# A transformer forward pass on one core: normalisation offsets and scales move from GpSimd to ScalarE, four diagonal buffers, scan weights split by VectorE, text first in the embedding

## The chip, the cores and the metric

The kernel runs on one core of a Trainium2 chip. The metric is device time in microseconds of one execution. Engines are named as in the profile: PE is TensorE, DVE is VectorE, ACT is ScalarE, POOL is GpSimd, SP is SyncE, which issues most DMAs. Times of day ("at 382.79") count from the start of the profiled span.

## The reference

The model has four layers over a batch of 4 sequences of 549 tokens (37 of an image, 512 of a text) with 256 features. All of it is float32. The parts that the change touches are these:

```
def _layernorm(x, gamma, beta, eps):            # also without gamma and beta
    mu = mean(x, -1); var = mean((x - mu)**2, -1)
    return (x - mu) * rsqrt(var + eps) * gamma + beta

h = concat(image_tokens(x), text_block(x_txt))  # embedding rows + position table, attention, relu ffn, 2 layer norms
h = h + L0_attn(layernorm(h))                   # delta rule; ends with a layer norm that has gamma and beta
h = h + L0_ffn(layernorm(h))                    # selected experts
h = h + L1_attn(layernorm(h))                   # its own layer norm (gamma, beta) on the normalised h, then a gated scan
h = h + L1_ffn(layernorm(h));  h = h + L2_attn(layernorm(h));  h = h + L2_ffn(layernorm(h))
h = h + L3_attn(layernorm(h))                   # its own rms norm (scale only) on the normalised h
h = h + L3_ffn(layernorm(h))
```

## The kernel before

The activations lie in SBUF with features on the partitions (two halves of 128) and the 2196 tokens along the free axis. The program is a row of blocks; each block has one instruction list for each engine, written out by hand and ordered by semaphores, and a block begins when all engines have left the one before. Every engine runs its list in order, so what stands behind a waiting instruction waits too.

**Normalisation.** `LayerNorm` (L117) is used for ten of them. It works in chunks: 6 of 366 tokens, or 4 of 512 in the two of the text block. For a chunk, PE multiplies by a matrix of 1/256 and so puts the mean on all partitions (L158); DVE subtracts it from both halves in one instruction (L260); ACT squares (L233); POOL adds the two halves (L196); PE sums over partitions to get a variance per token (L168); ACT takes the root (L242), DVE the reciprocal (L266); POOL multiplies the identity by these values and so lays them out as diagonal blocks (L206, the tile `diag`); PE spreads the diagonal over all partitions by a product (L173), and DVE multiplies by it (L280). Each engine's list is a loop over i with the later steps of older chunks inside: for instance, DVE's turn i holds the subtraction of chunk i, the reciprocal of chunk i-3 and the product of chunk i-4; ACT's turn i holds the square of chunk i and the root of chunk i-3.

Three variants matter. With gamma and beta (`tn` and `to` of the text block, `dno` at the end of the first attention), POOL multiplies and adds per partition, once for each half, after the product (`affine`, L217); in POOL's list this is turn i-6, behind the diagonals. `dno` has `add_to` too: DVE adds the result to `h` in a loop behind all its other work (L285). With `second` (`s1n` ahead of the scan, `a3n` ahead of the last attention) a chunk gets two spread products: a second root (L240), a second diagonal laid out by ACT (L250), a product with PE, the scale by gamma on DVE (L274, two instructions), and after it the first spread product and DVE's product. In `s1n` POOL then adds beta (L224). The diagonals have two buffers: POOL waits, before it lays out chunk n, for the spread product of chunk n-2 (`if n >= 2: pool.wait_ge(self.spread, n - 1)`), and ACT does the like for the second diagonal.

`s1n` also prepares the weights of the scan (`ScanWeights`): four matrices of 128 x 2048 are loaded, ACT rounds each to a high part (L1673), behind its part of the normalisation; POOL subtracts to get the low part for matrices 0 and 2 (L1679), DVE for 1 and 3 (L1685), each behind its own part of the normalisation.

**Embedding.** `embed` (L3267) looks up 2048 text rows and projects the image patches. SP issues the token numbers, then the position table, the patches, the patch weights and two small loads (all counted by `landed`), then 15 loads of text weights. POOL issues 16 indirect DMAs that fetch the rows, four for each sequence, and after them computes the low parts of the text weights (L3209, L3216). PE first multiplies the patches (L3359), then the text biases (L3223, once all text weights have landed), then transposes the rows (L3370). DVE finishes the image, adds the position table to the rows of each of the four sequences (L3348) and, after all four, copies the 16 transposed tiles out of PSUM (L3351).

Of the kernel before, what the change touches and what calls it, by code (L numbers as in the profile page):

```python
# [21 lines left out]
P = 128  # L22
# [94 lines left out]
class LayerNorm:  # L117

    def __init__(self, sc, tag, src, out, g, ps, gamma=None, beta=None, chunks=CH, width=CN, final=None,
# [10 lines left out]
        self.diag = sc.sb(tag + "_diag", [P, 2, self.sets, width])  # L130
# [22 lines left out]
    def tensor(self, nc, pe):  # L153
# [18 lines left out]
        def spread(i, n):  # L172
            return mm_(self.ps[:, i, 0:self.w], self.avg[0:r, :], self.diag[0:r, i % 2, n, :], start=True, stop=True)  # L173
# [17 lines left out]
    def gpsimd(self, nc, pool, landed=()):  # L191
        r = self.tile
        for i in range(self.n + 6):
# [5 lines left out]
            if 0 <= n < self.n:  # L199
                pool.wait_ge(self.rstd_ready, n + 1)  # L200
                if n >= 2:
                    pool.wait_ge(self.spread, n - 1)
                to = self.diag[0:r, n % 2, 0, :].rearrange("p (t q) -> p t q", q=r)
# [22 lines left out]
    def scalar(self, nc, act):  # L226
# [3 lines left out]
        for i in range(self.n + (3 if self.second is None else 4)):  # L230
# [14 lines left out]
            if self.second is not None and n >= 0:  # L245
                act.wait_ge(self.rstd_ready, n + 1)
                if n >= 2:
                    act.wait_ge(self.spread_2, n - 1)
                for t in range(self.tiles):
                    last = ac.activation(self.diag[0:r, n % 2, 1, t * r:(t + 1) * r], self.ident[0:r, 0:r],  # L250
                                         ACT.Identity, scale=self.rstd[0:r, n, 1, t:t + 1])
                last.then_inc(self.laid_out_2, 1)

    def vector(self, nc, dve, landed=()):
        ve = nc.vector
        r = self.tile
        for i in range(self.n + 5):
# [24 lines left out]
        if self.add_to is not None:  # L282
            for n in range(self.n):
# [4338 lines left out]
```

## Time and profile before

| | us |
|---|---|
| median of 3 runs (lowest, highest) | 2802.45 (2800.17, 2806.13) |
| the profiled execution | 2800.31 |
| its span, first to last instruction | 2798.5 |
| PE busy | 2334.9 (83% of the span) |
| DVE, ACT, POOL busy | 1268.4, 824.7, 665.2 |
| normalisations with gamma and beta: `tn`, `to`, `dno` (start of the block to start of the next) | 25.1, 26.7, 35.0 |
| normalisations with a second scale: `s1n`, `a3n` | 58.6, 37.9 |
| embedding (first load to start of the next block) | 38.9 |

In the rows, a line of the timeline is: start, duration, engine, line of the kernel, operation, written tile <- read tiles, shapes, count, and in brackets the engine's idle time before it and what ended it. A line that stands for several instructions has their count and the time from the first start to the last end. A row of groups ends with the total busy time, the mean of one, and the idle time of the engine before them. PEclk is the granted clock of PE, where 1.00 is 2.4 GHz and 0.50 is 1.2 GHz.

### The profile page before, as it was taken

Reading aid. Unit: us, or ns where it says so; the run is one execution under the profiler, and the core shown is the slowest. Engines: PE = TensorE matmul, PEld = TensorE weight load, DVE = VectorE, ACT = ScalarE, POOL = GpSimd, SP = SyncE. Lnnn points to the kernel's source line nnn. Section 1 sums busy time; section 2 is a strip of 40 time slices with the busy share of each in tenths; the row PEclk is TensorE's granted clock in tenths of the full one; section 3 lists DMA queues with packets and bytes.
Section 4 is the critical chain, followed back from the end, with each engine's and each line's share of the span. In section 5 each row is a group of like instructions: output and inputs, shape, how many; then the busy total and the mean of one; then the engine's idle time right before and its main releaser. Section 6 shows DMA issues by size and latency. Waiting matters only on the chain. (4 is left out here: it accounts for less than half of the span.)

```text
span 2798.5 us, 33454 instructions
## 1 busy us (share of the span) xinstructions
PE 2334.9 (83%) x12418; PEld 1578.3 (56%) x12418; DVE 1268.4 (45%) x2278; ACT 824.7 (29%) x1614; POOL 665.2 (24%) x809
## 2 busy tenths in 40 slices
PE   4999889777776778599978966899988897699995
PEld 3444334445554556499866744555544675466664
DVE  4777620365553466476343233444423553422222
ACT  1555512132231322443133422322314222122221
POOL 4011020333332334532102742000011100122222
PEclk7999989878888688699978977999978997699998
DMA  3000000020000312100030240000000004411113
GB/s 80 1 1 1 1 30 0 15 14 1 1 1 1 89 36 58 50 1 1 1 119 18 95 112 16 1 1 1 1 11 25 1 1 144 163 33 33 35 29 108
DMA packets 48983, 93.01 MB, mean 33 GB/s; under 512 B 17938, under 2 KB 33310, under 8 KB 47040
## 3 DMA queue, kind: packets, MB, share of 16 engines
q1 hardware_dynamic: 30120, 55.52, 6.2%
q0 software_dynamic: 15456, 26.42, 3.9%
q10 hardware_dynamic: 3256, 9.00, 1.1%
q8 instruction: 102, 1.67, 0.3%
q14 instruction: 49, 0.40, 0.0%
HBM read 68.13 MB, written 22.78 MB: 32 GB/s over the span
## 5 line engine op out<-in xcount | busy, mean ns | idle before, releaser
L652 PE MATMUL m_ps<-m_w,m_xt 128*128 (+1 forms) x744 | 293.9, 536 | 0.4 <-issue 0.4
L1009 DVE TENSOR_TENSOR m_hid<-m_act_g,m_ps 128x229 f32<-128x229 f32 (+1 forms) x168 | 64.6, 384 | 365.8 <-ACT m_act_g L822 365.8
L652 PEld LDWEIGHTS m_ps<-m_w,m_xt 128*128 128x128 f32 (+1 forms) x744 | 134.8, 192 | 102.0 <-issue 86.6
L686 PE MATMUL m_ps<-m_w,m_ht 114*128 (+2 forms) x744 | 179.0, 381 | 2.1 <-ACT m_y L843 1.5
L3087 DVE TENSOR_REDUCE ta_mx<-ta_ps_s 128x2 f32<-128x1024 f32 x128 | 150.7, 1219 | 48.1 <-PE ta_ps_s L2930 48.0
L1807 PE MATMUL sb_ps<-sb_uh,s_abc 128*128 128x276 f32 x768 | 152.9, 296 | 5.9 <-POOL sb_ul L1913 5.9
L759 POOL DMA_INDIRECT s_y<-m_y,m_slot x84 | 83.0, 989 | 292.0 <-ACT m_y L843 292.0
L3045 ACT ACTIVATE ta_pt<-ta_ps_s 128x1024 f32<-128x1024 f32 x128 | 124.6, 1023 | 67.4 <-PE ta_ps_s L2946 66.7
L686 PEld LDWEIGHTS m_ps<-m_w,m_ht 114*128 114x128 f32 (+2 forms) x744 | 133.0, 190 | 18.4 <-issue 3.4
L1807 PEld LDWEIGHTS sb_ps<-sb_uh,s_abc 128*128 128x128 f32 x768 | 124.7, 192 | 7.2 <-POOL sb_ul L1913 3.9
L822 ACT ACTIVATE m_act_g<-m_ps 128x229 f32<-128x229 f32 (+2 forms) x186 | 65.5, 352 | 194.3 <-PE m_ps L652 194.3
L1807 PE MATMUL sb_ps<-sb_ul,s_abc 128*128 128x276 f32 x384 | 113.0, 294 | 0.0
L741 POOL DMA_INDIRECT m_xg<-s_rows,m_token x84 | 81.2, 966 | 93.9 <-DVE m_token L1002 68.8
L843 ACT ACTIVATE m_y<-m_ps,m_gate 128x256 f32<-128x256 f32 x84 | 39.7, 473 | 155.0 <-PE m_ps L686 155.0
L2593 ACT ACTIVATE q2s_pt<-q2s_ps_s 37x1024 f32<-37x1024 f32 (+1 forms) x64 | 58.6, 915 | 89.0 <-PE q2s_ps_s L2369 82.6
L2643 DVE TENSOR_REDUCE q2s_mx<-q2s_ps_s 128x2 f32<-128x330 f32 (+1 forms) x64 | 56.5, 882 | 61.1 <-PE q2s_ps_s L2369 58.5
L2296 POOL TENSOR_TENSOR q2s_ctx<-q2s_part 128x512 f32<-128x512 f32 x8 | 10.1, 1267 | 291.0 <-DVE q2s_part L2687 291.0
L2357 PE MATMUL q2s_ps_t<-g_xn,q_wq 128*96 128x512 f32 x128 | 63.8, 621 | 16.3 <-DVE q2s_qs L2668 12.6
L1807 PEld LDWEIGHTS sb_ps<-sb_ul,s_abc 128*128 128x128 f32 x384 | 74.1, 193 | 0.1
L672 PEld LDWEIGHTS m_ps<-g_ident,m_hid 128*115 128x115 f32 (+2 forms) x372 | 48.4, 162 | 42.3 <-issue 19.7
L2965 PE MATMUL ta_ps_o<-ta_pt,ta_v 128*32 128x512 f32 x512 | 69.0, 612 | 1.8 <-ACT ta_pt L3045 1.1
L1887 ACT ACTIVATE sb_abc<-sb_ps,s_vec 128x552 f32<-128x552 f32 x48 | 34.0, 720 | 120.1 <-PE sb_ps L1807 120.1
(756 smaller groups left out, 5155.6 us busy)
## 6 DMA issues: line engine op xcount, KB each, us to landing
m_w<-in_m_w SPq DMA_DIRECT2D x8, 2144.0 KB, 8.9
m_w<-in_m_w SPq DMA_DIRECT2D x1, 5120.0 KB, 20.8
f_w<-in_f_w SPq DMA_DIRECT2D x27, 128.0 KB
tx_w<-in_L_txt_w SPq DMA_DIRECT2D x2, 1024.0 KB
s_rows<-f_rows SPq DMA_DIRECT2D x2, 1008.0 KB
s_extra<-f_zero SPq DMA_DIRECT2D x1, 2016.0 KB
s_rows<-m_rows ACTq DMA_DIRECT2D x6, 336.0 KB
s_rows<-g_xn ACTq DMA_DIRECT2D x6, 336.0 KB
```

What stands on the lines that cost most here:

```text
L652: mm = nc.tensor.matmul(ps[0:n, u_bank(q, c), 0:2 * (f1 - f0)], xt[q % 2][:, k, 0:n], both[:, :, k, f0:f1], start=(k == 0), stop=(k == KD ...
L686: mm = nc.tensor.matmul(ps[0:n, Y_BANK, 0:D], ht[q % 2][0:FT[f], f, 0:n], of[0:FT[f], f * D:(f + 1) * D], start=(f == 0), stop=(f == NF - 1))
L741: nc.gpsimd.indirect_dma_start(xg[j % X_RING][:], None, dram["s_rows"], bass.IndirectOffsetOnAxis(ap=routes.token[:, j:j + 1], axis=0)).th ...
L759: nc.gpsimd.indirect_dma_start(dram["s_y"], bass.IndirectOffsetOnAxis(ap=routes.slot[:, j:j + 1], axis=0), y[j % RING][:], None).then_inc( ...
L822: nc.scalar.activation(act_to[0:n, f0:f1], ps[0:n, u_bank(q, c), 0:f1 - f0], ACT.Silu).then_inc(silu_done, 1)
L1009: v.tensor_tensor(hid[q % 2][:, f0:f1], act_g[q % len(act_g)][:, f0:f1], ps[:, u_bank(q, c), f1 - f0:2 * (f1 - f0)], ALU.mult).then_inc(hi ...
L1807: mm = mm_(o[:, c], w.abc[part][:, n, k, m * P:(m + 1) * P], x[:, k, c * N:(c + 1) * N], start=(k == 0 and i == 0), stop=(k == KI - 1 and ...
L2357: mm = mm_(ps_t[0:96], w.wq[:, k, h, :], src[:, k, b * S + I:(b + 1) * S], start=(k == 0), stop=(k == KD - 1))
L2593: ac.activation(pt[0:rows, i % 4, :, 0:n], slot("P", i)[0:rows, :, 0:n], ACT.Exp, scale=SCALE).then_inc(act_took, 1)
L2965: mm = mm_(ps_o[32 * h:32 * h + 32, :], v_of(gr, b, t, h), pt[:, m % 3, h, :], start=(t == 0), stop=(t == NTL - 1), skip_group_check=True)
L3045: ac.activation(pt[:, i % 3, 2 * pair:2 * pair + 2, :], slot(("P", i, pair)), ACT.Exp, scale=0.25).then_inc(act_took, 1)
L3087: ve.tensor_reduce(mx[:, s % 2, t, 2 * pair:2 * pair + 2], slot(("M", m, pair)), AX_X, ALU.max).then_inc(dve_took, 1)
```

## The change

`affine` moves from POOL's list to ACT's, at ACT's turn i-5 behind the root and the second diagonal of that turn; it becomes an activation with a per-partition scale and bias. The wait for the loads of gamma and beta moves along with it. The diagonals have four buffers. The additions of `dno` stand in DVE's loop at turn i-7. POOL computes the low part of scan weight 0 only, DVE of 1, 2 and 3. In the embedding SP issues the position table and the text weights ahead of the image's loads; DVE adds positions and copies out tiles sequence by sequence, and finishes the image last; PE transposes the rows first, with five buffers in place of six, takes the text biases before the last sequence, and multiplies the patches last.

```diff
@@ class LayerNorm
+    DIAGS = 4
-        self.diag = sc.sb(tag + "_diag", [P, 2, self.sets, width])
+        self.diag = sc.sb(tag + "_diag", [P, self.DIAGS, self.sets, width])
-            return mm_(self.ps[:, i, 0:self.w], self.avg[0:r, :], self.diag[0:r, i % 2, n, :], start=True, stop=True)
+            return mm_(self.ps[:, i, 0:self.w], self.avg[0:r, :], self.diag[0:r, i % self.DIAGS, n, :], start=True, stop=True)
@@ gpsimd
-        for i in range(self.n + 6):
+        for i in range(self.n + 3):
...
-                if n >= 2:
-                    pool.wait_ge(self.spread, n - 1)
+                if n >= self.DIAGS:
+                    pool.wait_ge(self.spread, n - self.DIAGS + 1)
...
-            n = i - 6
-            if n >= 0:
-                self.affine(nc, pool, n, landed)
@@ affine
-    def affine(self, nc, pool, n, landed):
+    def affine(self, nc, act, n, landed):
         if self.gamma is not None:
             for sem, value in landed if n == 0 else ():
-                pool.wait_ge(sem, value)
-            pool.wait_ge(self.scaled, n + 1)
+                act.wait_ge(sem, value)
+            act.wait_ge(self.scaled, n + 1)
             for k in range(KD):
-                last = nc.gpsimd.tensor_scalar(self.final(k, n), self.at(self.out, k, n), self.gamma[:, k:k + 1],
-                                               self.beta[:, k:k + 1], ALU.mult, ALU.add)
+                last = nc.scalar.activation(self.final(k, n), self.at(self.out, k, n), ACT.Identity,
+                                            scale=self.gamma[:, k:k + 1], bias=self.beta[:, k:k + 1])
             last.then_inc(self.normed, 1)
         if self.second is not None and self.second[3] is not None:
-            pool.wait_ge(self.scaled_2, n + 1)
+            act.wait_ge(self.scaled_2, n + 1)
             for k in range(KD):
                 to = self.at(self.second[0], k, n)
-                nc.gpsimd.tensor_scalar(to, to, self.second[3][:, k:k + 1], None, ALU.add)
+                nc.scalar.activation(to, to, ACT.Identity, bias=self.second[3][:, k:k + 1])
@@ scalar
-        for i in range(self.n + (3 if self.second is None else 4)):
+        for i in range(self.n + 5):
...
+            if i >= 5:
+                self.affine(nc, act, i - 5, landed)
@@ vector
-        for i in range(self.n + 5):
+        for i in range(self.n + 7):
...
-        if self.add_to is not None:
-            for n in range(self.n):
-                dve.wait_ge(self.normed, n + 1)
-                ve.tensor_tensor(self.all(self.add_to, n), self.all(self.add_to, n), self.all(self.out, n), ALU.add)
+            n = i - 7
+            if self.add_to is not None and n >= 0:
+                self.add(nc, dve, n)
@@ ScanWeights
     def gpsimd(self, pool, which):
-        for n in which[::2]:
+        for n in which[:1]:
...
     def vector(self, dve, which):
-        for n in which[1::2]:
+        for n in which[1:]:
@@ embed
             sp.dma_start(idx[:], dram["x_txt"]).then_inc(idx_landed, 16)
-            for a, b in ((pos, "c_pos_txt"), (patches, "patches"), (w, "L0_tok_W"), (vec, "tok_vec"),
-                         (pos_img, "L0_tok_pos_embedding")):
+            sp.dma_start(pos[:], dram["c_pos_txt"]).then_inc(pos_landed, 16)
+            w_text.load(sp)
+            for a, b in ((patches, "patches"), (w, "L0_tok_W"), (vec, "tok_vec"), (pos_img, "L0_tok_pos_embedding")):
                 sp.dma_start(a[:], dram[b]).then_inc(landed, 16)
-            w_text.load(sp)
...
+            place_rows(0)
+            for b in range(NB):
+                if b + 1 < NB:
+                    place_rows(b + 1)
+                copy_turned(b)
+            place_images()
 
         @block.tensor
         def _(pe):
-            pe.wait_ge(landed, 16 * 5)
+            def turn_rows(b):
+                pe.wait_ge(placed, b + 1)
+                for t in range(b * TT, (b + 1) * TT):
+                    if t >= 5:
+                        pe.wait_ge(copied, t - 4)
+                    for k in range(KD):
+                        mm = nc.tensor.transpose(ps[:, t % 5, k * P:(k + 1) * P], rows[:, t, k * P:(k + 1) * P],
+                                                 g.ident[:])
+                    mm.then_inc(turned, 1)
+
+            for b in range(NB):
+                if b == NB - 1:
+                    w_text.tensor(pe, ps[:, 5])
+                turn_rows(b)
+            pe.wait_ge(landed, 16 * 4)
             for m in range(KD):
                 for k in range(KP):
                     mm = nc.tensor.matmul(ps_i[:, m, 0:N_P], w[:, k, m * P:(m + 1) * P], patches[:, k, :], ...)
             mm.then_inc(img_ready, 1)
```

## Rows read from the trace of the kernel before

**Rows 1.** Timeline of `tn`, its end

```profile
378.67 1.22 DVE L280 TENSOR_TENSOR tx_xt<-tx_xt,tn_ps 128x1024 f32<-128x1024 f32 x1 [4.58 <-PE tn_ps L173]
...
381.52 0.17 DVE L266 RECIPROCAL tn_ln_rstd<-tn_ln_rstd 128x4 f32<-128x4 f32 x1
...
382.79 6.01 POOL L217 TENSOR_SCALAR tx_xt<-tx_xt,tx_vec 128x512 f32<-128x512 f32 x8
...
384.97 1.22 DVE L280 TENSOR_TENSOR tx_xt<-tx_xt,tn_ps 128x1024 f32<-128x1024 f32 x1 [0.49 <-PE tn_ps L173]
```

**Rows 2.** Groups of ACT over the whole span, shapes apart

```profile
L3038 ACT ACTIVATE ta_kh<-ta_ps_t,tw_bias,tw_rows 128x512 fp32r<-128x512 f32 x16 | 12.4, 778 | 22.5 <-PE ta_ps_t L2903 22.5
...
L2050 ACT ACTIVATE t_x<-t_ps,t_bias 128x366 f32 x12 | 6.1, 562 | 0.6 <-PE t_ps L2034 0.5
```

**Rows 3.** Timeline of `to`, its end

```profile
523.95 6.01 POOL L217 TENSOR_SCALAR g_h<-tx_xt,tx_vec 128x512 f32<-128x512 f32 x8
...
525.18 1.22 DVE L280 TENSOR_TENSOR tx_xt<-tx_xt,to_ps 128x1024 f32<-128x1024 f32 x1 [0.48 <-PE to_ps L173]
```

**Rows 4.** Timeline of `dno`, its end

```profile
918.96 8.68 POOL L217 TENSOR_SCALAR g_xn<-g_xn,dn_vec 128x366 f32<-128x366 f32 x8
...
920.65 0.92 DVE L280 TENSOR_TENSOR g_xn<-g_xn,dno_ps 128x732 f32<-128x732 f32 x1 [1.12 <-PE dno_ps L173]
...
927.67 0.92 DVE L285 TENSOR_TENSOR g_h<-g_h,g_xn 128x732 f32<-128x732 f32 x1 [1.11 <-POOL g_xn L217]
```

**Rows 5.** Groups of POOL from 894 to 1172, shapes apart: the diagonals

```profile
L206 POOL TENSOR_TENSOR s1n_ln_diag<-g_ident,s1n_ln_rstd 122x366 f32<-122x366 f32 x6 | 4.8, 798 | 8.8 <-PE s1n_ps L173 7.9 <-DVE s1n_ln_rstd L266 0.9
...
L206 POOL TENSOR_TENSOR dno_ln_diag<-g_ident,dno_ln_rstd 122x366 f32<-122x366 f32 x6 | 4.8, 797 | 3.6 <-DVE dno_ln_rstd L266 3.6
```

**Rows 6.** Timeline of `a3n`

```profile
2127.48 1.28 ACT L229 ACT_TABLE_LOAD   x1 [2.02 <-PEq L94]
...
2148.71 2.81 PE L173 MATMUL a3n_ps<-a3n_ln_diag,g_avg 122*128 122x366 f32 x4
2148.79 0.97 ACT L250 ACTIVATE a3n_ln_diag<-g_ident,a3n_ln_rstd 122x122 f32<-122x122 f32 x3 [2.94 <-DVE a3n_ln_rstd L266]
...
2150.34 1.10 DVE L274 SCALAR_TENSOR_TENSOR a_x<-g_xn,a_vec,a3n_ps 128x366 f32<-128x366 f32 x2 [1.58 <-PE a3n_ps L173]
...
...
2164.21 0.92 DVE L280 TENSOR_TENSOR g_xn<-g_xn,a3n_ps 128x732 f32<-128x732 f32 x1 [0.31 <-PE a3n_ps L173]
```

**Rows 7.** Timeline of `s1n`, its end

```profile
1138.33 2.81 PE L173 MATMUL s1n_ps<-s1n_ln_diag,g_avg 122*128 122x366 f32 x4
...
1148.71 5.50 ACT L1673 CAST s_abc<-s1m_raw 128x2048 fp32r<-128x2048 f32 x3
...
1154.69 4.64 DVE L1685 TENSOR_TENSOR s_abc<-s1m_raw,s_abc 128x2048 fp32r<-128x2048 f32 x2
1162.65 4.49 POOL L1679 TENSOR_TENSOR s_w_in<-s1m_raw_in,s_w_in 128x2048 fp32r<-128x2048 f32 x1
1167.11 4.49 POOL L1679 TENSOR_TENSOR s_abc<-s1m_raw,s_abc 128x2048 fp32r<-128x2048 f32 x1
```

**Rows 8.** The embedding's timeline

```profile
11.80 5.60 PE L3359 MATMUL em_ps_i<-em_patches,em_w 128*128 128x144 f32 x24 [11.80 <-DMA em_pos_img<-in_L_tok_pos_embedding]
...
25.57 1.86 PE L3223 MATMUL em_ps<-em_raw_bias,em_twice 128*128 128x2 f32 x8 [8.18 <-DMA tw_wo<-in_ta_wo]
...
29.48 5.83 DVE L3348 TENSOR_TENSOR em_rows<-em_rows,em_pos 128x1024 f32<-128x1024 f32 x1 [4.60 <-DMA em_rows<-in_L_txt_emb,em_idx]
...
32.52 1.69 POOL L3216 TENSOR_TENSOR tw_wv_low<-em_raw_v,tw_wv 128x128 fp32r<-128x128 f32 x4
...
36.36 5.38 DVE L3351 COPY tx_xt<-em_ps 128x256 f32<-128x256 f32 x16
```

**Rows 9.** One line of the embedding: DVE's position adds (durations in ns, lowest/median/highest)

```profile
L3348 DVE TENSOR_TENSOR em_rows<-em_rows,em_pos x4: 1212/1222/5826, 18.2 to 35.2; 128x1024 f32<-128x1024 f32 x4
```

**Rows 10.** Busy time by stretch (us): PE, PEld, DVE, ACT, POOL, PE clock, DMA share, GB/s

```profile
40.00:42.00 2.00, 1.09 (x7) 0.85 (x5) 1.74 (x6) 0.00 (x0) 0.00 (x0) 0.85 0.00 0
```

More of the change, by code:

```diff
@@ L244, in scalar @@
             n = i - 4
-            if self.second is not None and n >= 0:
+            if self.second is not None and 0 <= n < self.n:
                 act.wait_ge(self.rstd_ready, n + 1)
-                if n >= 2:
-                    act.wait_ge(self.spread_2, n - 1)
+                if n >= self.DIAGS:
+                    act.wait_ge(self.spread_2, n - self.DIAGS + 1)
                 for t in range(self.tiles):
-                    last = ac.activation(self.diag[0:r, n % 2, 1, t * r:(t + 1) * r], self.ident[0:r, 0:r],
+                    last = ac.activation(self.diag[0:r, n % self.DIAGS, 1, t * r:(t + 1) * r], self.ident[0:r, 0:r],
                                          ACT.Identity, scale=self.rstd[0:r, n, 1, t:t + 1])
                 last.then_inc(self.laid_out_2, 1)
+            if i >= 5:
+                self.affine(nc, act, i - 5, landed)
     def vector(self, nc, dve, landed=()):
@@ L1631, in _ @@
         def _(pool):
-            ln.gpsimd(nc, pool, [(landed, 16 * len(loads))] if loads else [])
+            ln.gpsimd(nc, pool)
             if weights is not None:
@@ L1637, in _ @@
         def _(act):
-            ln.scalar(nc, act)
+            ln.scalar(nc, act, [(landed, 16 * len(loads))] if loads else [])
             if weights is not None:
@@ L3333, in _, with place_rows @@
             w_text.clear(v)
[L3334 to L3335 removed]
+            dve.wait_ge(pos_landed, 16)
             img = g.h[:].rearrange("p k (b s) -> p k b s", s=S)
[L3337 to L3345 removed]
+            def place_rows(b):
                 dve.wait_ge(gathered[b], 16 * TT)
@@ L3348, in _, with copy_turned @@
                 v.tensor_tensor(r, r, pos[:], ALU.add).then_inc(placed, 1)
-            for t in range(T):
-                dve.wait_ge(turned, t + 1)
-                v.tensor_copy(xt[:, :, t * P:(t + 1) * P],
-                              ps[:, t % 6, 0:D].rearrange("p (k n) -> p k n", k=KD)).then_inc(copied, 1)
+            def copy_turned(b):
+                for t in range(b * TT, (b + 1) * TT):
+                    dve.wait_ge(turned, t + 1)
+                    v.tensor_copy(xt[:, :, t * P:(t + 1) * P],
+                                  ps[:, t % 5, 0:D].rearrange("p (k n) -> p k n", k=KD)).then_inc(copied, 1)
@@ new lines, in place_images @@
+            def place_images():
+                dve.wait_ge(landed, 16 * 4)
+                dve.wait_ge(img_ready, 1)
+                for k in range(KD):
+                    pk = pos_img[:, k, :].rearrange("p (a s) -> p a s", a=1)
+                    v.scalar_tensor_tensor(img[:, k, :, 1:S_IMG],
+                                           ps_i[:, k, 0:N_P].rearrange("p (b s) -> p b s", b=NB), vec[:, 0, k:k + 1],
+                                           pk[:, :, 1:S_IMG].to_broadcast([P, NB, S_IMG - 1]), ALU.add, ALU.add)
+                    v.tensor_tensor(img[:, k, :, 0:1].rearrange("p b a -> p (b a)"),
+                                    vec[:, 1, k:k + 1].to_broadcast([P, NB]), pos_img[:, k, 0:1].to_broadcast([P, NB]),
+                                    ALU.add).then_inc(img_done, 1)
@@ L3361, in _ @@
             mm.then_inc(img_ready, 1)
-            w_text.tensor(pe, ps[:, 5])
-            for t in range(T):
-                pe.wait_ge(placed, t // TT + 1)
-                if t == 5:
-                    pe.wait_ge(w_text.bias_done, 3)
-                if t >= 6:
-                    pe.wait_ge(copied, t - 5)
-                for k in range(KD):
-                    mm = nc.tensor.transpose(ps[:, t % 6, k * P:(k + 1) * P], rows[:, t, k * P:(k + 1) * P],
-                                             g.ident[:])
-                mm.then_inc(turned, 1)
     return w_text
```

26 lines of the change are left out of this document (11 added, 15 removed).

## The prediction
> **What bounds the kernel now.** I read the busy table first: PE is busy for most of the span, but in the long middle stages, which the change leaves alone. Then I took the timeline of each block that the change touches and looked at one thing: which instruction ends last, since the next block starts only when all engines have left. The answers differ. In `tn`, `to` and `dno` the end is POOL's row of gamma/beta operations, which start when DVE's products are nearly over [rows 1, 3, 4]; in `s1n` it is POOL too, with two subtractions of 4.49 us each while all others stand idle [rows 7]; in `a3n` it is DVE's last product, in step with PE [rows 6]. In the embedding it is DVE's copies, after a late position add [rows 8]. PE clock matters only where PE paces: there two spread products take 2.81 us in `a3n` [rows 6].
>
> **`tn`.** Before: POOL's eight operations run from 382.79 to 388.80, though DVE's last product ended at 384.97 + 1.22 = 386.19 [rows 1]. Removed: those 6.01 us. Added on ACT: two activations per chunk. None with scale and bias from SBUF to SBUF at 512 columns is shown; the nearest are 778 ns (512 columns, scale and bias, from PSUM) and 562 ns (366 columns, bias) [rows 2]. I take 0.72 us, with 0.6 and 0.78 as ends, and a pair at 1.35 since neighbours overlap by some 0.1. The last pair starts at 386.2 and ends at 387.55: gain 388.80 - 387.55 = 1.25 us. It is less than the row removed because the last pair stays exposed.
>
> The added wait: ACT's wait for chunk 0's product stands ahead of the root of chunk 3. The product ends at 378.67 + 1.22 = 379.89, the pair at 381.25, the root (0.26) at about 381.45; DVE wants it for the reciprocal at 381.52, behind another product [rows 1]. That fits by a tenth. Ends: +0.3 to +1.5 us gained.
>
> **`to`.** The same shape: POOL ended at 523.95 + 6.01 = 529.96, DVE's last product at 526.40, so ACT ends at 527.75 [rows 3]. Gain 2.2 (ends 1.2 and 2.5).
>
> **`dno`.** Before: POOL until 918.96 + 8.68 = 927.64, then the last addition until 928.59 [rows 4]. After: ACT needs some 1.1 us a chunk (2 x 0.56 [rows 2]) and follows DVE's products closely. DVE does the additions of chunks 0 and 1 in gaps in which it waited for PE; four remain behind the last product, which ends at 921.57: 921.57 + 4 x 0.92 = 925.25 [rows 4]. Gain 3.3, ends 2.4 and 4.5 (an addition more, or two fewer, behind the product).
>
> **Four diagonals.** POOL's idle time before a diagonal names PE's spread product for 7.9 us in `s1n`, but in `dno` only DVE's reciprocal [rows 5]. So two buffers bind only where there are two scales, and the edit is worth nothing in the plain normalisations: DVE's reciprocal covers it. In `a3n`, PE starts the pair of spreads for chunks 2 and 1 at 2148.71, 2.81 us for two; less the drain, that is 1.22 each; DVE starts on one 1.63 after its beginning [rows 6]. With the diagonal of chunk 3 no longer waiting, four spreads go back to back at 2148.7, 2149.9, 2151.2 and 2152.4. Late next is the reciprocal of chunk 4, behind DVE's product of chunk 1 (2150.34 + 1.10 + 0.92 = 2152.4), then 0.97 of ACT's diagonal: the fifth spread starts at 2153.8, the following at 2155.0, 2156.2 (chunk 5's second scale) and 2157.4. Chunk 5's scale is done at 2156.2 + 1.63 + 1.10 = 2158.95, its last spread gives DVE work at 2158.95 + 1.63 = 2160.6, before at 2164.21 [rows 6]. Gain 3.6, ends 2 (one loop more through the reciprocal) and 4.5.
>
> **`s1n`.** The same steps stand 1010.38 us earlier (1138.33 against 2148.71 [rows 6, 7]); chunk 5's second scale is done at 1148.6. ACT adds its pair, 1.1, until 1149.7 and only then starts the four roundings, 5.50/3 = 1.83 each: high parts at 1151.5, 1153.3, 1155.2, 1157.0. (Before, ACT had them from 1146.9: it starts 2.8 later.) POOL subtracts weight 0 from 1151.5 for 4.49, until 1156.0. DVE has three subtractions, 4.64/2 = 2.32 each [rows 7]. If they ran freely from 1153.3, they would end at 1160.3. But the embedding's row speaks against that: DVE's add, with both inputs in SBUF like the subtraction, took 5.83 us beside POOL's subtractions where it takes 1.22 alone, and ended 1.1 after POOL's last one (35.31 and 34.21) [rows 8, 9]. So I let DVE start at 1156.0: 1156.0 + 3 x 2.32 = 1162.95. Before, POOL ended at 1167.11 + 4.49 = 1171.60. Gain 8.65, ends 6.5 and 11.3.
>
> By the Trainium skill (SBUF — State Buffer, "Who interferes with whom"), a VectorE instruction with two SBUF inputs and a GpSimd instruction that reads SBUF exclude each other for a whole instruction, and the one that comes second waits. By that rule the block ends at 1162.95, and without it at 1160.3; the embedding's add is what the rule says, but there DVE waited through a whole run of POOL instructions, not one.
>
> **The embedding.** SP's reordering moves bytes, but the number of loads and row fetches stays, and POOL issues the fetches one after another as before. So I leave the arrival of the third sequence's rows at 29.48, inside POOL's subtractions, and the add still ends at 35.31 [rows 8]. From there DVE has four copies (5.38/16 = 0.34 each, 1.35), the last add 1.22 (37.9), then eight copies; PE's bias products, 1.86, begin after the third sequence's transposes, about 37.0, so the last sequence turns from 38.9 to 40.6 (estimates, at the copies' pace and a little over). Then come 24 instructions for the patches, 5.60 us, which stood at 11.80 beside the row fetches: that cover is gone [rows 8]. DVE's finish of the image, about 1.1, is exposed behind them. At the pace shown, the block's work ends at 40.6 + 5.6 + 1.1 = 47.3; before, at 36.36 + 5.38 = 41.74. Loss 5.6. The granted clock was 0.85 in 40 to 42, mostly the level of 2.4 GHz, after PE had turned rows alongside the copies from 36.4 on [rows 8, 10]; if it is so here, where it turns rows from 35.3 on, the patches take half, and the loss is 2.9. I take 2.9, with -0.5 (rows of the third sequence land before POOL begins) and 5.6 as ends.
>
> **The sum.** 1.25 + 2.2 + 3.3 + 3.6 + 8.65 = 19.0 gained, 2.9 lost, net 16.1. The profiled execution took 2800.31 (span 2798.5 and 1.8 around it), so one like it takes 2784.2. That execution lies 2.1 under the median of the runs; moved by that, 2786. Upper ends together: 24.3 + 0.5 gained, 2777.7; lower ends: 12.4 - 5.6 = 6.8, 2795.7.
>
> **The rivals.**
> - *DVE is not held up* (POOL and DVE subtract side by side) and the embedding costs nothing: 2.65 + 2.9 more gained, 2780.5. For: the subtractions are few. Against: the 5.83 us add.
> - *ACT becomes the bound.* In each of the four normalisations its queue now holds a wait for DVE's product ahead of the root of a later chunk, and the slack in `tn` is 0.1 us. If the roots come late by one activation pair, a chunk's chain (reciprocal, diagonal, spread) slips by about 1.3 in each, 1.5 in `s1n`: 5.5 lost, 2791.5. For: the order in ACT's list. Against: in `dno` the roots have slack of 1 us or more.
> - *The move turns slower: table loads.* If an activation with scale and bias pointers and the root need different tables, ACT loads one at each switch, 1.28 us [rows 6]. In `tn`, `to` and `dno` there are 14 groups, so 28 switches, 36 us, nearly all on the path: 2786 + 36 = 2822. It decides from 13 exposed loads on. Against it: the scaled identity of the second diagonal already stands between roots, and its row names DVE, not a load, ahead of it [rows 6].
> - *Nothing is gained:* the embedding costs 5.6 and the split stays behind POOL, so that the rest sinks into the scatter of runs: 2798 to 2806.
>
> **Chances.** The forecast 0.66 (its own range 2782 to 2791), DVE free 0.15, ACT bound 0.11, table loads 0.03, nothing 0.05. Within 0.2%, 5.6 us, is what a measurement of this kernel can hardly tell from no change; faster by more than that means under 2796.8. The first three cases lie there: 0.91 after a little for their upper tails; same 0.06; slower 0.03. The range 2777 to 2796 holds the ends of the sum.
>
> **What would show it.** In `tn` and `to` ACT's pair follows DVE's last product by 1.35 us and POOL is silent there; in `dno` four additions stand behind the last product; in `a3n` no diagonal waits for PE; in `s1n` DVE's first subtraction lasts well over 2.4 us or starts late, and the block is 8 to 9 us shorter; in the embedding PE's patches come after 40 and the block is longer. Wrong would be: table loads between roots, a root that DVE waits for, an embedding no longer than before, or rows of the third sequence added before 27.

## The result, and the profile after

| | before | changed |
|---|---|---|
| median (lowest, highest), us | 2801.31 (2795.61, 2812.04), 8 runs | 2784.82 (2774.61, 2793.8), 8 runs |
| ratio, 95% interval | | 0.9936 [0.9915, 0.9957] |
| the profiled execution; its span | 2800.31; 2798.5 | 2784.87; 2783.1 |

The changed kernel is 0.64% faster; the forecast was 2786.0. By blocks, where a block lasts from the first write of one of its tiles to the first write of the next block's (for `a3n` to the end of its last spread product, 1.3 us before the next block's products):

| block | forecast gain | before | changed | gain |
|---|---|---|---|---|
| embedding | -2.9 | 37.60 | 39.55 | -1.95 |
| `tn` | 1.25 | 25.04 | 24.13 | 0.91 |
| `to` | 2.2 | 26.72 | 25.70 | 1.02 |
| `dno` | 3.3 | 35.00 | 32.62 | 2.38 |
| `s1n` | 8.65 | 58.61 | 48.58 | 10.03 |
| `a3n` | 3.6 | 36.69 | 31.28 | 5.41 |
| together | 16.1 | | | 17.80 |

The spans of these two executions differ by 15.4, so 2.4 us were lost in blocks that the change does not touch.

**`tn` and `to`.** From the kernel before, a product of `tn` and the first spread product of `to`:

```profile
380.38 1.22 DVE L280 TENSOR_TENSOR tx_xt<-tx_xt,tn_ps 128x1024 f32<-128x1024 f32 x1 [0.40 <-PE tn_ps L173]
...
518.08 3.42 PE L173 MATMUL to_ps<-to_ln_diag,g_avg 128*128 128x512 f32 x4
```

The ends of both in the timeline of the changed kernel, beside [rows 1, 3]:

```profile
380.58 1.52 ACT L216 ACTIVATE tx_xt<-tx_xt,tx_vec 128x512 f32<-128x512 f32 x2 [4.80 <-DVE tx_xt L281]
...
380.97 1.22 DVE L281 TENSOR_TENSOR tx_xt<-tx_xt,tn_ps 128x1024 f32<-128x1024 f32 x1 [0.40 <-PE tn_ps L175]
...
382.00 0.24 ACT L241 ACTIVATE tn_ln_rstd<-tn_ps,g_eps 128x4 f32<-128x4 f32 x1
...
382.28 0.18 DVE L267 RECIPROCAL tn_ln_rstd<-tn_ln_rstd 128x4 f32<-128x4 f32 x1
...
385.74 1.22 DVE L281 TENSOR_TENSOR tx_xt<-tx_xt,tn_ps 128x1024 f32<-128x1024 f32 x1 [0.67 <-PE tn_ps L175]
387.00 1.52 ACT L216 ACTIVATE tx_xt<-tx_xt,tx_vec 128x512 f32<-128x512 f32 x2 [0.37 <-DVE tx_xt L281]
...
516.14 3.40 PE L175 MATMUL to_ps<-to_ln_diag,g_avg 128*128 128x512 f32 x4
...
521.19 0.18 DVE L267 RECIPROCAL to_ln_rstd<-to_ln_rstd 128x4 f32<-128x4 f32 x1 [0.38 <-ACT to_ln_rstd L241]
...
522.54 2.08 PE L175 MATMUL to_ps<-to_ln_diag,g_avg 128*128 128x512 f32 x2 [0.70 <-POOL to_ln_diag L208]
...
525.91 1.52 ACT L216 ACTIVATE g_h<-tx_xt,tx_vec 128x512 f32<-128x512 f32 x2 [1.26 <-DVE tx_xt L281]
```

ACT's last pair stands right behind DVE's last product, and POOL is gone from the end. A pair takes 1.52, not 1.35. In `tn` the root of chunk 3 stands behind the first pair and ends at 382.24; DVE's reciprocal follows at 382.28, 1.31 behind the start of the product ahead of it, where before it was 1.14 (380.38 to 381.52 [rows 1]). So it comes 0.17 late there. In `to` DVE waits 0.38 for the root, and the last two spread products take 2.08.

**`dno`.** Its end:

```profile
914.94 0.92 DVE L281 TENSOR_TENSOR g_xn<-g_xn,dno_ps 128x732 f32<-128x732 f32 x1 [0.30 <-PE dno_ps L175]
915.78 3.40 DVE L289 TENSOR_TENSOR g_h<-g_h,g_xn 128x732 f32<-128x732 f32 x4
915.89 1.27 ACT L216 ACTIVATE g_xn<-g_xn,dn_vec 128x366 f32<-128x366 f32 x2 [0.78 <-DVE g_xn L281]
```

Exactly four additions stand behind the last product; before, the last one waited for POOL at 927.67 [rows 4]. POOL itself had been held up there: beside DVE's additions three of its eight instructions took 1.44, 2.06 and 2.05 us in place of 0.65, so 3.6 of the 8.68 were waiting. In the kernel before:

```profile
921.49 5.07 DVE L285 TENSOR_TENSOR g_h<-g_h,g_xn 128x732 f32<-128x732 f32 x5
...
L217 POOL TENSOR_SCALAR g_xn<-g_xn,dn_vec x12: 647/652/2055, 914.5 to 927.0; 128x366 f32<-128x366 f32 x12
```

**`a3n`.** PE in the changed kernel, from the first gap-free row to the next block:

```profile
2138.45 6.64 PE L175 MATMUL a3n_ps<-a3n_ln_diag,g_avg 122*128 122x366 f32 x12
2145.88 1.47 PE L175 MATMUL a3n_ps<-a3n_ln_diag,g_avg 122*128 122x366 f32 x4 [0.80 <-ACT a3n_ln_diag L249]
2147.93 0.88 PE L175 MATMUL a3n_ps<-a3n_ln_diag,g_avg 122*128 122x366 f32 x2 [0.58 <-DVE a_x L275]
2150.09 0.47 PE L3590 MATMUL a_ps<-a_x,a_w 128*128 128x275 f32 x1 [1.27 <-PEq L1614]
```

Where four instructions took 2.81 in [rows 6], twelve run in one row and the later four take 1.47. No gap names POOL's diagonal.

**`s1n`.** Its end, beside [rows 7], and below it DVE's subtractions as one line (shortest, median and longest in ns):

```profile
1138.93 1.88 ACT L1677 CAST s_w_in<-s1m_raw_in 128x2048 fp32r<-128x2048 f32 x1
1140.71 5.50 ACT L1677 CAST s_abc<-s1m_raw 128x2048 fp32r<-128x2048 f32 x3
1140.89 4.51 POOL L1683 TENSOR_TENSOR s_w_in<-s1m_raw_in,s_w_in 128x2048 fp32r<-128x2048 f32 x1 [5.25 <-ACT s_w_in L1677]
1142.64 9.31 DVE L1689 TENSOR_TENSOR s_abc<-s1m_raw,s_abc 128x2048 fp32r<-128x2048 f32 x3 [2.85 <-ACT s_abc L1677]
...
L1689 DVE TENSOR_TENSOR s_abc<-s1m_raw,s_abc x3: 2276/2277/4907, 1142.6 to 1149.7; 128x2048 fp32r<-128x2048 f32 x3
```

DVE's first subtraction lasts 4.91, the other two 2.28: it begins 1.75 behind POOL's and ends 1142.64 + 4.91 - (1140.89 + 4.51) = 2.15 behind its end.

**The embedding.** DVE, PE and POOL in the timeline, beside [rows 8]:

```profile
30.23 3.80 POOL L3212 TENSOR_TENSOR tw_wk_low<-em_raw_k,tw_wk 128x256 fp32r<-128x256 f32 x4
...
30.27 1.81 DVE L3346 TENSOR_TENSOR em_rows<-em_rows,em_pos 128x1024 f32<-128x1024 f32 x1 [3.62 <-DMA em_rows<-in_L_txt_emb,em_idx]
...
33.61 2.75 DVE L3346 TENSOR_TENSOR em_rows<-em_rows,em_pos 128x1024 f32<-128x1024 f32 x1 [0.21 <-DMA em_rows<-in_L_txt_emb,em_idx]
36.29 2.73 DVE L3351 COPY tx_xt<-em_ps 128x256 f32<-128x256 f32 x8
...
38.18 4.58 PE L3392 MATMUL em_ps_i<-em_patches,em_w 128*128 128x144 f32 x24
...
42.88 0.37 DVE L3359 SCALAR_TENSOR_TENSOR g_h<-em_ps_i,em_vec,em_pos_img 128x144 f32<-128x144 f32 x1 [3.87 <-PE em_ps_i L3392]
```

The copies are done at 39.02, 2.7 earlier than before; then the patches and the image stand alone until 43.67. The third sequence's add took 1.81 in place of 5.83.

**Where time was lost.** The first 20 us of the attention behind `a3n`, before and changed (busy time of PE, PEld, DVE, ACT and POOL, then the clock):

```profile
2165.40:2185.40 20.00, 12.95 (x52) 9.58 (x52) 14.10 (x13) 2.88 (x4) 13.66 (x10) 0.88 0.00 1
```

```profile
2150.05:2170.05 20.00, 14.37 (x52) 10.72 (x52) 12.70 (x13) 2.88 (x4) 13.18 (x10) 0.86 0.00 1
```

The same 52 products take PE 1.4 us longer. Behind `a3n` the attention lasts 1.4 longer as well (179.6 against 178.2), so of the 5.4 gained in `a3n` 4.0 are left. The other untouched blocks add up to 1.0 lost, with large terms of both signs: the delta rule behind `dnn` gained 4.3, the query stream of the third layer's attention (`q2s`) lost 6.6, the two normalisations `q2n` and `t2n` lost 1.8 and 2.6. These follow in the experiments.

### The profile page after: what moved, and what is told of

Read it like the earlier page. It is cut to its first block and busy times, and to the rows that moved or that the text cites. A ratio compares the mean times of both kernels' runs of the same rounds, so it can differ in the third digit from the quotient of the medians.

```text
span 2783.1 us, 33425 instructions
## 1 busy us (share of the span) xinstructions
PE 2331.4 (84%) x12418; PEld 1575.6 (57%) x12418; DVE 1268.1 (46%) x2279; ACT 849.8 (31%) x1654; POOL 622.1 (22%) x768
```

## The experiments

Theory: each normalisation loses the row that ended last, as worked out ahead; DVE and POOL exclude each other; the embedding loses by its exposed end; what differs elsewhere is the granted clock of the one execution. Rivals: DVE is not held up; ACT is the bound; four buffers change the plain normalisations. A kernel without an interval has one profiled execution, so it is read by blocks; where two executions of the same work differ, blocks are compared at like granted clocks.

**The embedding alone**, on the kernel before.

> The kernel before with the new embedding alone. Block lengths are from the first write of a block to that of the next. Theory (the embedding loses by its order, the image's product and DVE's finish of the image being exposed at its end): the embedding lasts 39.5 us as in the changed kernel, 2.0 more than before; PE's 24 instructions for the patches come after 38 us; s1n stays at 58.6, dno at 35.0, a3n at 37.9. Rival (the blocks far behind differ because the start was changed): q2n goes to 39.0, the scan's neighbour q2s to 336, t2n to 30.6. If these two blocks show other lengths again, they scatter from run to run.

```diff
 (kernel before) + the new embed(), SP waits at its end
```

Measured: embedding 36.66, with the patches at 35.37; `s1n` 58.57, `dno` 34.96. So it was 0.9 shorter than the 37.60 before, not 2.0 longer: a miss, and one execution is too few. Over all profiles of this work the new order gave 36.40, 36.66, 36.79, 37.02, 37.44, 38.05, 38.52, 39.41 and 39.55 (mean 37.76), the old order 35.32, 36.19 and 37.60 (mean 36.37). And `q2n` was 38.89, though this kernel has the old normalisations: the changed kernel's 39.00 is not the normalisations' doing, nor the new embedding's, since the kernel with the new split alone shows 39.12 below.

**Two diagonal buffers**, on the changed kernel.

> The changed kernel with two diagonal buffers in place of four. Theory (two buffers bind only where there are two scales): a3n is longer by 3.5 to 5.5 us, s1n by 3 to 4 of the 10.0 that it gained; tn, to, dnn, q2n, t2n and dno within 0.5 us of the changed kernel, but for the granted clock. Rival (four buffers cost the plain normalisations something): q2n goes back from 39.0 to 37.2 and t2n from 30.6 to 28.1.

```diff
-    DIAGS = 4
+    DIAGS = 2
```

Measured: `s1n` 51.73 (+3.15; from its first spread product to the next block 38.36 against 33.48, since its start was 1.7 shorter here, at a clock of 0.88 and not 0.73). `a3n` as a whole lasted 38.51 (+7.2), but its start, up to the first write of `a_x`, takes 12.8 to 16.8 by the clock; from there on it took 24.05 against 18.5 in the changed kernel: +5.5. POOL and PE in `a3n` of this kernel:

```profile
2150.77 0.80 POOL L208 TENSOR_TENSOR a3n_ln_diag<-g_ident,a3n_ln_rstd 122x366 f32<-122x366 f32 x1 [3.02 <-PE a3n_ps L175]
```

```profile
2147.81 2.81 PE L175 MATMUL a3n_ps<-a3n_ln_diag,g_avg 122*128 122x366 f32 x4
2151.62 2.81 PE L175 MATMUL a3n_ps<-a3n_ln_diag,g_avg 122*128 122x366 f32 x4 [1.00 <-POOL a3n_ln_diag L208]
```

POOL waits for PE's spread and PE for POOL's diagonal, 3.81 a turn. `q2n` (36.46) and `t2n` (26.36) are shorter than in the changed kernel, but four buffers show 36.45 and 26.36 too (the kernels below with all subtractions on DVE and with gamma and beta on POOL). So the buffers bind only where there are two scales. In `to`, 24.46 here, PE's last two spreads took 1.13 where the changed kernel had 2.08; no wait for a buffer shows there. The first 20 us of the attention behind `a3n` again:

```profile
2164.85:2184.85 20.00, 12.96 (x52) 9.58 (x53) 14.10 (x13) 2.88 (x4) 13.66 (x10) 0.89 0.00 1
```

With two buffers PE needs 12.96 for the 52 products, as in the kernel before. So the slower start there comes with the four buffers: all four profiles with two show 13.0, all ten with four 14.4. The attention as a whole took 178.2 to 178.5 with two and 179.6 in nine of the ten with four; in the tenth (the next kernel) it took 178.0 in spite of the slow start.

**Gamma and beta back on POOL**, the additions of `dno` still between the chunks.

> The changed kernel with gamma and beta (and the offset of s1n) back on GpSimd; the additions of dno stay between the chunks. Theory (the move to ACT is what shortens tn, to and dno): tn 25.0 (+0.9), to 26.7 (+1.0), dno 34 to 35 (+1.5 to +2.4); s1n 50 to 51 (+1.5 to +2.5, since POOL's weight subtraction then starts behind its offsets); a3n, which has an offset too or none, within 0.5. Rival (the additions between the chunks are what shortens dno): dno stays at 32.6 to 33.

```diff
-            if i >= 5:
-                self.affine(nc, act, i - 5, landed)     # ACT's list
+            if i >= 6:
+                self.affine(nc, pool, i - 6, landed)    # POOL's list, tensor_scalar as before
```

Measured: `tn` 25.23, `to` 26.47, `s1n` 52.03, `dno` 36.22; the last two are longer than expected, and `dno` longer than the 35.00 of the kernel before. POOL's last row in `dno`, and DVE's additions as a group:

```profile
918.18 7.94 POOL L218 TENSOR_SCALAR g_xn<-g_xn,dn_vec 128x366 f32<-128x366 f32 x8
```

```profile
L289 DVE TENSOR_TENSOR g_h<-g_h,g_xn 128x732 f32<-128x732 f32 x6 | 6.3, 1055 | 2.2 <-POOL g_xn L218 2.2
```

POOL's row is still the end, and the additions beside it hold both up: POOL needs 7.94 for eight where 0.65 each is its median, DVE 1055 ns for one where 912 is its time beside ACT. So the rival falls: the place of the additions alone gains nothing. (That it costs 1.2 does not follow: in the kernel before POOL's row was held up by the additions as well, 8.68, and the spread products ran at another clock; see the square below.)

**The new split alone**, on the kernel before.

> The kernel before with the new split of the scan weights alone: POOL subtracts weight 0, DVE weights 1, 2 and 3. Theory (POOL's second subtraction of 4.49 us is the end of s1n and nothing else is late there): s1n 54.1 us, 4.5 less than before. Rival (DVE waits for POOL, so its third subtraction takes the place of POOL's second): s1n 55 to 57. All other blocks as before; where dc, q2s, q2n or t2n differ from 335.0, 329.8, 37.2 and 28.1, that is scatter of the run.

```diff
-        for n in which[::2]:      # POOL
+        for n in which[:1]:
-        for n in which[1::2]:     # DVE
+        for n in which[1:]:
```

Measured: `s1n` 53.90, 4.7 less (forecast 4.5). The end of `s1n`:

```profile
1146.86 11.00 POOL L224 TENSOR_SCALAR s_xg<-s_xg,s_norm_b 128x366 f32<-128x366 f32 x5
...
1148.64 6.98 DVE L1685 TENSOR_TENSOR s_abc<-s1m_raw,s_abc 128x2048 fp32r<-128x2048 f32 x3
1157.84 4.49 POOL L1679 TENSOR_TENSOR s_w_in<-s1m_raw_in,s_w_in 128x2048 fp32r<-128x2048 f32 x1
```

Here POOL is the one that waits: five offsets of 1.21 (its median) need 11.00 beside DVE's three subtractions, one of them 4.89. The rest of the kernel, whose code is that of before, shows `q2n` 39.12, `q2s` 333.51 and `t2n` 26.36 against 37.20, 329.81 and 28.06.

**The old split**, on the changed kernel: POOL 0 and 2, DVE 1 and 3.

> The changed kernel with the old split of the scan weights: POOL subtracts weights 0 and 2, DVE 1 and 3. Theory (POOL and DVE exclude each other, so DVE's first subtraction ends only behind POOL's first one, 1145.40 in the changed kernel; then DVE 2.28, POOL 4.5, DVE 2.28 in some order): s1n 49 to 51.1 us, 0.5 to 2.5 longer than the 48.6 of the changed kernel. Rival (they work side by side): POOL's second one ends 9.0 after its first began, and s1n is 46.5, 2 us shorter.

Measured: `s1n` 50.50, +1.9. The two engines at its end:

```profile
1145.76 4.52 POOL L1683 TENSOR_TENSOR s_w_in<-s1m_raw_in,s_w_in 128x2048 fp32r<-128x2048 f32 x1 [5.27 <-ACT s_w_in L1677]
1147.51 11.41 DVE L1689 TENSOR_TENSOR s_abc<-s1m_raw,s_abc 128x2048 fp32r<-128x2048 f32 x2 [2.85 <-ACT s_abc L1677]
1150.24 6.54 POOL L1683 TENSOR_TENSOR s_abc<-s1m_raw,s_abc 128x2048 fp32r<-128x2048 f32 x1
...
L1689 DVE TENSOR_TENSOR s_abc<-s1m_raw,s_abc x2: 4914/5744/6575, 1147.5 to 1152.3; 128x2048 fp32r<-128x2048 f32 x2
```

They take turns: POOL until 1150.28, DVE until 1147.51 + 4.91 = 1152.42, POOL until 1156.78, DVE until 1158.92. Each end is the other's end plus one undisturbed subtraction (2.28 on DVE, 4.51 on POOL) less 0.15: 2.14, 4.36, 2.14. The rival (46.5) falls.

**All four subtractions on DVE**, none on POOL.

> The changed kernel with all four subtractions of the scan weights on DVE, none on POOL. Theory (POOL's one subtraction of 4.51 us holds DVE for 2.7 of the 4.91 that DVE's first one lasts): four of 2.28 from 1140.9 on end at 1150.0 where three ended at 1151.95; s1n 46.6 us, 2 shorter. Rival (DVE's first one is long for another reason, the roundings of ACT beside it for instance): s1n 49 to 51, since DVE has one more to do.

```diff
-        for n in which[:1]:       # POOL
+        for n in which[:0]:
-        for n in which[1:]:       # DVE
+        for n in which:
```

Measured: `s1n` 45.17. The end of it:

```profile
1135.91 1.88 ACT L1677 CAST s_w_in<-s1m_raw_in 128x2048 fp32r<-128x2048 f32 x1
...
1137.82 2.29 DVE L1689 TENSOR_TENSOR s_w_in<-s1m_raw_in,s_w_in 128x2048 fp32r<-128x2048 f32 x1 [1.05 <-ACT s_w_in L1677]
1140.03 6.68 DVE L1689 TENSOR_TENSOR s_abc<-s1m_raw,s_abc 128x2048 fp32r<-128x2048 f32 x3
```

From the first rounding to DVE's end it is 10.8 (1146.71 - 1135.91); in the changed kernel 13.0 (1151.95 - 1138.93). So 2.2 are the subtractions', as the theory has it, and the other 1.2 lie ahead of the roundings, where the granted clock was 0.69 against 0.64 over the block. One subtraction more on DVE is cheaper than one on POOL.

**The root first**: ACT's pair one turn later.

> The changed kernel with ACT's offsets and scales one turn later, so that the root of chunk n+3 stands ahead of the pair of chunk n. Theory (the root behind a pair costs next to nothing in tn, and 0.4 us in to, where DVE waited 0.38 for it): tn within 0.3 of 24.1, to shorter by 0.3 to 1, dno within 0.5 of 32.6. Rival (ACT is the bound, by the roots that come late): tn and to each shorter by 1 to 1.5 us. In s1n the pair of the last chunk stays where it is: within 0.5 of 48.6.

```diff
-            if i >= 5:
-                self.affine(nc, act, i - 5, landed)
+            if i >= 6:
+                self.affine(nc, act, i - 6, landed)
```

Measured: `tn` 23.19, `to` 24.39, `dno` 31.31, `s1n` 46.67: all shorter, `tn` and `to` nearly as the rival has it (0.9 and 1.3), but for the most part not by its mechanism. The end of `to`:

```profile
519.73 1.13 PE L175 MATMUL to_ps<-to_ln_diag,g_avg 128*128 128x512 f32 x2 [1.06 <-POOL to_ln_diag L208]
521.19 1.12 PE L175 MATMUL to_ps<-to_ln_diag,g_avg 128*128 128x512 f32 x2 [0.33 <-POOL to_ln_diag L208]
```

PE's last spreads took 1.12 here and 2.08 in the changed kernel. At like clocks most of the gain vanishes: `tn` 23.19 at 0.853 against 23.43 at 0.854 with the old order (in the kernel two below), `to` 24.39 at 0.835 against 24.46 at 0.846 with two buffers, and `dno` 31.31 and `s1n` 46.67 stand as 31.32 (old split) and 46.60 (next kernel) without the edit. Blocks also differ ahead of their first spread product, where the edit changes nothing. Counted from there to the next block, `tn` takes 10.50 against 10.68 (two below), and `to` 11.20 against 11.56 (the old embedding, three below), at clocks of 0.79 to 0.80. So the root behind a pair costs 0.2 us in `tn` and 0.4 in `to`, where DVE waited 0.38 for it; ACT is not the bound.

**The image first** in the embedding, with the additions and copies still sequence by sequence.

> The changed kernel, but in the embedding the image's loads stand ahead of the text weights, PE multiplies the patches first and DVE finishes the image behind the first sequence's rows; the additions and copies stay sequence by sequence. Theory (the embedding's end is the exposed image: 4.58 us of PE and 0.8 of DVE behind the last transposes at 37.9 in the changed kernel): DVE's last copy is the end, and the embedding lasts 34 to 36 us where the new order gave 36.7 to 39.6 in four executions. Rival (the text weights arrive late then, and with them the biases and POOL's work, as in the kernel before, where PE had the biases at 25.6): 37 or more. All other blocks as in the changed kernel.

```diff
+            (patches, w, vec, pos_img loads)
             w_text.load(sp)
-            (patches, w, vec, pos_img loads)
...
             place_rows(0)
+            place_images()
...
+            (PE: wait for the image's loads, 24 products)
             (PE: turn_rows, biases ahead of the last)
-            (PE: wait for the image's loads, 24 products)
```

Measured: embedding 34.27, below all others; `s1n` 46.60 at a clock of 0.72, `dno` 32.61. PE and then DVE:

```profile
12.02 5.72 PE L3388 MATMUL em_ps_i<-em_patches,em_w 128*128 128x144 f32 x24 [12.02 <-DMA em_pos_img<-in_L_tok_pos_embedding]
```

```profile
32.52 1.48 DVE L3346 TENSOR_TENSOR em_rows<-em_rows,em_pos 128x1024 f32<-128x1024 f32 x1 [0.92 <-DMA em_rows<-in_L_txt_emb,em_idx]
33.92 2.73 DVE L3351 COPY tx_xt<-em_ps 128x256 f32<-128x256 f32 x8
```

The patches lie under the row fetches again, and DVE ends at 36.65. The next block starts at 38.56, 1.6 behind POOL's last subtraction; what fills that stays open.

**The additions behind everything** in `dno`, gamma and beta on ACT.

> The changed kernel with the additions of dno behind all other work of DVE, as in the kernel before; gamma and beta stay on ACT. Theory (of the gain in dno, the two additions that DVE did while it waited for PE are worth 2 x 0.92): dno is 1.2 to 2.2 us longer than with the additions between the chunks at the same granted clock, so 33.8 to 34.8 at a clock near 0.66, or 32.5 to 33.5 near 0.71. Rival (all of the gain is ACT's, and DVE's end is set by the last product either way): 32.6 or 31.3, no change.

```diff
-            n = i - 7
-            if self.add_to is not None and n >= 0:
-                self.add(nc, dve, n)
+        if self.add_to is not None:
+            for n in range(self.n):
+                self.add(nc, dve, n)
```

Measured: `dno` 33.80 at a clock of 0.652, against 32.61 at 0.649 to 0.658: 1.2 longer, the low end of what was expected. With the kernels above this makes a square. The second column counts from the first spread product to the next block, the third is the clock there:

| | `dno` | from the first spread | clock |
|---|---|---|---|
| POOL, additions behind (before) | 35.00 | 23.73 | 0.53 |
| POOL, between | 36.22 | 24.35 | 0.50 |
| ACT, behind | 33.80 | 21.93 | 0.50 |
| ACT, between (changed) | 32.61 | 20.74 | 0.50 |
| ACT, between (old split) | 31.32 | 20.04 | 0.54 |

At a clock of 0.50 the place of the additions gains 1.2 beside ACT, and the move to ACT gains 3.6 with them between. Beside POOL the place shows no effect: the two rows differ by 0.6, and the clock alone is worth 0.7 in the last two. `tn` was 23.43 (clock 0.854), with no edit there.

**The old embedding**, on the changed kernel.

> The changed kernel with the old embedding. Theory (the new embedding costs a little, and both scatter with the moment at which the third sequence's rows meet POOL's subtractions): the embedding lasts 35.3 to 37.6 us, as in the two executions of the old order so far; the seven of the new order lie at 36.4 to 39.6, mean 37.7. Rival (the new order costs nothing): over 37.6. Other touched blocks as in the changed kernel: s1n 46.6 or 48.6, dno 31.3 or 32.6.

Measured: 36.19, within the bounds named; the third sequence's add waited there again (two additions in one row of 5.71). The other blocks: `s1n` 48.40, `dno` 32.61, `to` 24.44.

**Three edits together** (image first, all subtractions on DVE, root first).

> The changed kernel with three edits together: the image first in the embedding, all four subtractions of the scan weights on DVE, and the root of a chunk ahead of the pair of an older one on ACT. Theory (the gains add up, as they lie in separate blocks): embedding 34.3 (-3.4 against the mean of the new order), s1n 45 (-2.2 from the subtractions), tn and to -0.1 but for the clock: 5.5 to 6 us less than the changed kernel, so 2778 to 2780 where that one takes 2785, and 0.991 of the kernel before. Rival (what is gained is lost again in the following blocks, whose granted clock takes other values): no difference from the changed kernel that 5 rounds can tell.

Measured: 2772.7 (2770.88 to 2784.68, 4 runs; expected 2778 to 2780), 0.9894 [0.9878, 0.9910] of the kernel before. In its profiled execution, the slowest of the four, the embedding took 35.41 and `s1n` 46.24 at a clock of 0.648, 2.3 less than the changed kernel at 0.641.

**The changed kernel again**, beside it on the same chip.

> The changed kernel once more, on the same chip as the combined one. Expected: 0.9915 to 0.9957 of the kernel before, as measured already. Of its blocks, tn 24.1, to 24.5 or 25.7, dno 31.3 or 32.6, s1n 46.6 or 48.6, the a3n normalisation behind its first scale 18.4 to 18.5; dc, q2n, q2s and t2n at any of the values seen so far (330.7 to 335.0, 36.5 to 39.1, 329.8 to 343.0, 26.4 to 30.7). If these four come out as in the first profile of the changed kernel, they belong to it; theory: they do not, they follow the granted clock of the execution.

Measured: 2784.28 (2772.91 to 2789.14, 6 runs), 0.9936 [0.9916, 0.9955]. So the combined kernel beats both: the intervals do not meet, if only by 0.0006. Its edits account for 2.9 (embedding, mean of two against the mean of nine), 2.2 and some 0.5; the medians differ by 11.6, and what is more than 5.6 is not explained by any block and left open. The 14 runs of the changed kernel lie in two groups, 3 at 2773 to 2775 and 11 at 2783 to 2794; of the four combined runs three lie at 2771 to 2773 and one at 2785. So much of the 11.6 may be how the few runs fell.

This second profile of the same program, 2774.78 us against 2784.87, shows how untouched blocks differ. `q2s` in the kernel before, the changed kernel and this one:

```profile
1718.50:2047.50 329.00, 288.56 (x1676) 179.15 (x1676) 149.86 (x302) 93.88 (x149) 13.10 (x16) 0.97 0.00 1
```

```profile
1699.20:2035.00 335.80, 295.99 (x1676) 183.95 (x1676) 149.86 (x302) 94.03 (x149) 13.29 (x16) 0.94 0.00 1
```

```profile
1696.50:2028.70 332.20, 291.18 (x1676) 181.21 (x1676) 149.80 (x302) 94.04 (x149) 13.36 (x16) 0.96 0.00 1
```

The same instructions, DVE and ACT the same to 0.2 us, PE's time going with its clock. Over the 14 profiles, whatever the kernel: `q2s` 329.8 to 346.0, the delta rule 330.7 to 337.5, `q2n` 36.5 to 39.1, `t2n` 26.4 to 30.7. So the 6.6 lost in `q2s` does not belong to the change: the same program shows 336.4 and 332.7. Whether the 4.3 gained in the delta rule does is not settled. The three kernels with the old normalisations all show 335.0, and six of the eleven other profiles, both of the changed kernel among them, 330.7; but the old split, whose code up to there is the changed kernel's, shows 334.9. `s1n` was 47.35 here; the executions with the changed code of `s1n` lie at 46.6 to 48.6, and they differ largely ahead of the first spread product (13.2 to 15.1).

## Why the prediction was right

- **The method held.** In `tn`, `to`, `dno`, `s1n` and `a3n` the work that ended last was removed and the block ended with the instruction named: ACT's pair, four additions, the subtractions, the spreads. The six terms come to 17.8 where 16.1 was forecast, and 2.4 lost elsewhere bring it to 15.4. That the total is so close is in part luck: three terms came out 0.3 to 1.2 too high and three 0.9 to 1.8 too low, and the 2.4 are the balance of larger scatter (4.3 gained, 6.6 lost) in two executions.
- **`tn`, 1.25 against 0.91.** At one clock (0.79) it is 25.04 and 24.03 to 24.13, a gain of 0.9 to 1.0. The pair was mis-sized: 1.52 for 1.35, one instruction 805 ns and not 720. And the added wait, which was to fit by a tenth, did not: the root made DVE's later products 0.2 late.
- **`to`, 2.2 against 1.02.** The block's start alone, up to the first spread product, took 11.9 to 13.6 us by the execution (11.88 with the old code in the kernel with the new embedding alone, whose `to` was 25.04), so the gain is read from there on: 13.15 before, 11.56 and 11.57 in two kernels that keep the changed code of `to` but for the number of buffers in one, with the last spreads at 1.13. That is 1.6. The 0.6 that is missing is the pair (0.17 longer) and DVE's last product, 0.46 later, most of it by the root behind the pair. In the first profile the last spreads took 2.08, and it is 12.52: the clock took another 1.0, and 0.4 came back ahead of the first spread. The term left out the root and the clock.
- **`dno`, 3.3 against 2.38.** The four additions are as forecast. At a clock of 0.71 the block is 31.3 (gain 3.7), at 0.65 it is 32.6. Before, it ran at 0.68; the 31.3 is the better comparison, for its start (11.28) and the clock of its spreads (0.54) are those of before (11.27, 0.53). That 3.6 us of POOL's last row were waits beside DVE's additions the forecast did not see; it did not need it, as the row went as a whole.
- **Four diagonals, 3.6 against 5.4.** The loop through POOL went, as said. What was mis-sized is PE: the sum kept 1.22 for a spread (two instructions) all along, read at a clock near 0.5, but after twelve instructions without a gap two spreads took 1.47 with their drain, where the sum had 2.81. Then 1.4 went back in the next block, whose 52 first products took longer; no term stood for that. Net 4.0, near the forecast by two errors.
- **`s1n`, 8.65 against 10.03.** The roundings began 35.28 behind the block's start where 36.4 had been worked out: the same faster spreads. (In other executions of the same code the whole block took 46.6 to 48.6.) From the first rounding on, 13.25 was forecast and 13.02 measured, with DVE held up as the forecast chose. By the Trainium skill (SBUF — State Buffer, "Who interferes with whom") the second of the two instructions waits for the whole first one. The old split on the changed kernel agrees both ways (2.14 from POOL's end to DVE's, twice; 4.36 from DVE's to POOL's).
- **The embedding, -2.9 against -1.95, and -1.4 by the means.** The step that failed is the third sequence's add, put at 35.31 because DVE would wait for all of POOL's subtractions: it ended at 32.08, having got in between two of them. So the last turn came at 36.42 and not at 38.9. A second error took part of that back: the patches, put at half of 5.60 because of the granted clock, took 4.58. They and the image (0.8) stand exposed as forecast. "An embedding no longer than before" was named as a sign of being wrong: five of the nine executions of the new order are shorter than the 37.60 of the first profile before, so the loss is one of means, with ranges that overlap.
- **The rivals.** DVE is not held up: refuted by the old split and by all on DVE. ACT as the bound: refuted by the root first; its mechanism is there, but with 0.2 us in `tn` and 0.4 in `to`, not 1.3. Table loads: the changed kernel has 31 of them in its groups of ACT, as before, none at the roots or pairs. Nothing gained: the ratio excludes it.

## What to carry to other kernels

For each block find the instruction that ends last, and price only what replaces it; of a row taken away, the last piece of its successor stays. Work moved from POOL to another engine can free DVE and itself, since here instructions of the two that read SBUF took turns: 3.6 us of POOL's last row in `dno` were such waits, and the fourth subtraction was cheaper on the busier DVE than on the idle POOL. When single blocks are compared, compare them at one granted clock and from one instruction on, and take two profiles of each before crediting a block with a few microseconds.

## What the runs showed of the hardware beyond that

- Where DVE and POOL met instruction by instruction they alternated exactly, but a waiting engine could also miss its turn: DVE's add, 1.22 alone, lasted 5.83 us in a run of POOL's subtractions before [rows 8, 9] and 4.59 in the combined kernel, and 1.81 in the changed one; one of POOL's offsets, 1.21 alone, lasted 4.89 beside DVE's subtractions of 2.28 (the new split alone). The same program can show either: in the kernel with the new split alone, whose embedding is that of before, the add lasted 1.55.
- A block whose code is the same took one of a few lengths from execution to execution, with the granted clock: `q2n` 36.5, 37.2 or 38.9 to 39.1, `t2n` 26.4, 28.1 or 30.6. Executions of the changed kernel thus lie between 2773 and 2794 us.
- With its gaps gone PE had a higher clock in `a3n` (0.66 over its last 20 us, before 0.54), and the block behind it began slower by 1.4. Two buffers in place of four, on the changed kernel, undo both (0.53 and 12.96 us for the first 52 products). Why a denser `a3n` is followed by a slower start stays open.
